# W2 kept in DRAM as bf16, weights gathered in halves, lists and tokens one place further ahead

### What does this kernel compute?

```python
x = x + _layernorm(attn(_layernorm(x), Wq, Wk, Wv, Wo))        # 16 heads, causal, position bias
x = x + _layernorm(ffn(x, ...))

def _L0_ffn_ref(x, ln_g, ln_b, rW, rb, W1, b1, W2, b2):        # E = 8 experts, top 2
    z = _layernorm(x, ln_g, ln_b)
    probs = jax.nn.softmax(jnp.einsum('bth,he->bte', z, rW) + rb, axis=-1)
    topv, topi = jax.lax.top_k(probs, TOP_K)
    mask = jnp.sum(jax.nn.one_hot(topi, E, dtype=probs.dtype) * topv[..., None], axis=-2)
    w = mask / jnp.maximum(jnp.sum(mask, axis=-1, keepdims=True), 1e-08)
    hid = jax.nn.gelu(jnp.einsum('bth,ehf->btef', z, W1) + b1, approximate=False)
    outs = jnp.einsum('btef,efh->bteh', hid, W2) + b2
    return x + jnp.sum(outs * w[..., None], axis=2)
```

### What was edited?

W2 of experts 1 to 7 is cast once to a bf16 copy in DRAM (`w2b`), in 56 direct DMAs of 32 rows, one every 5 steps of attention. Weight gathers take halves of a matrix in place of quarters; those of W2 read the bf16 copy. All b1 rows are loaded at the start into `b1a`, and VectorE picks those of each place with a one-hot product and a sum, so there is no b1 gather. Lists have a buffer for each place and are gathered 4 places ahead (before: 3), z rows 3 places ahead (before: 2) with 4 buffers (before: 3). GpSimd's order in the loop changes with it.

```diff
-    w1_in = din("w1", [E * 4 * 128, 4096], F32)
-    w2_in = din("w2", [E * 4 * 128, 4096], F32)
-    b1_in = din("b1h", [E * 128, 16], F32)
+    w1_in = din("w1", [E * 2 * 128, 8192], F32)
+    w2_in = din("w2", [E * 2 * 128, 8192], F32)
+    b1_in = din("b1h", [128, E * 16], F32)
+    w2b = dscr("w2b", [(E - 1) * 2 * 128, 8192], BF16)
...
+                if it >= 16 and (it - 16) % 5 == 0 and ncast < 56:
+                    e.wait_ge(s_sc, 2 * it + 1)
+                    r0 = 32 * ncast
+                    e.dma_start(out=w2b[r0:r0 + 32, :], in_=w2_in[256 + r0:288 + r0, :], max_dma_last_dim=8192
+                                ).then_inc(s_cw, 16)
+                    ncast += 1
...
             def z_gather(p):
-                e.wait_ge(s_li, p + 1)
-                if p >= 3:
-                    e.wait_ge(s_t, 2 * (p - 2))
+                e.wait_ge(s_li, max(p - 2, 1))
+                if p >= 4:
+                    e.wait_ge(s_t, 2 * (p - 3))
...
             def w_gather(p, q):
                 h = p % 2
                 if p >= 2:
-                    if q < 4:
-                        e.wait_ge(s_h, 16 * (p - 2) + 4 * (q + 1))
-                    else:
-                        e.wait_ge(s_m2, 16 * (p - 2) + 4 * (q - 3))
-                src = w1_in if q < 4 else w2_in
-                col = (1 + q % 4) * NPL + p
-                dst = W1s[h] if q < 4 else W2s[h]
-                e.indirect_dma_start(out=dst[:, (q % 4) * 4096:(q % 4 + 1) * 4096], out_offset=None, in_=src,
+                    e.wait_ge(s_h if q < 2 else s_m2, 16 * (p - 2) + 8 * (q % 2 + 1))
+                src = w1_in if q < 2 else w2b
+                col = (1 + q) * NPL + p
+                dst = W1s[h] if q < 2 else W2s[h]
+                e.indirect_dma_start(out=dst[:, (q % 2) * 8192:(q % 2 + 1) * 8192], out_offset=None, in_=src,
                                      in_offset=bass.IndirectOffsetOnAxis(idx[:, col:col + 1], 0),
...
-            for p in range(3):
+            for p in range(4):
                 list_gather(p)
             e.wait_ge(s_zs, 16 * 16)
             z_gather(0)
-            b1_gather(0)
             b2_gather(0)
             z_gather(1)
...
-            for q in range(8):
-                w_gather(1, q)
-            b1_gather(1)
+            w_gather(1, 0)
+            w_gather(1, 1)
+            e.wait_ge(s_cw, 16 * 56)
+            w_gather(1, 2)
+            w_gather(1, 3)
             b2_gather(1)
-            for p in range(NPL + 1):
-                if p + 3 < NPL:
-                    if p >= 3:
-                        e.wait_ge(s_y, p - 2)
-                    list_gather(p + 3)
-                if p + 2 < NPL:
-                    z_gather(p + 2)
-                    b1_gather(p + 2)
+            z_gather(2)
+            for p in range(NPL):
+
+                if p + 4 < NPL:
+                    list_gather(p + 4)
                 if p >= 1:
                     y_scatter(p - 1)
-                    if p + 1 < NPL:
-                        b2_gather(p + 1)
                 if p + 2 < NPL:
-                    for q in range(8):
-                        w_gather(p + 2, q)
+                    w_gather(p + 2, 0)
+                    w_gather(p + 2, 1)
+                if p + 3 < NPL:
+                    z_gather(p + 3)
+                if 1 <= p < NPL - 1:
+                    b2_gather(p + 1)
+                if p + 2 < NPL:
+                    w_gather(p + 2, 2)
+                    w_gather(p + 2, 3)
+            y_scatter(NPL - 1)
...
+            for lo, hi in ((0, 12), (12, NPL)):
+                m = hi - lo
+                e.tensor_tensor(ap(b1t, 0, [[128, m], [8, 16], [1, 8]]), ap(oneh, 8 * lo, [[8, m], [0, 16], [1, 8]]),
+                                ap(b1a, 0, [[0, m], [1, 16], [16, 8]]), ALU.mult)
+                e.drain()
+                r = e.reduce_sum(b1p[:, 16 * lo:16 * hi], ap(b1t, 0, [[8, 16 * m], [1, 8]]), axis=AX)
+                e.drain()
+            r.then_inc(s_b1, 1)
```

More of the change, by code:

```diff
@@ L234, in build_core_program @@
         dat = vt("dat", [128, 8], F32, CB + 2752)
+        b1a = vt("b1a", [128, 128], F32, CB + 2816)
         xh = [vt("xh%d" % i, [128, 1024], F32, (148 + 4 * i) * KB) for i in range(4)]
@@ L257, in build_core_program @@
         zg = [vt("zg%d" % i, [128, 2048], BF16, (164 + 4 * i) * KB) for i in range(3)]
+        zg.append(vt("zg3", [128, 2048], BF16, 192 * KB))
         zT = [vt("zTa", [128, 2048], BF16, 176 * KB), vt("zTb", [128, 2048], BF16, 180 * KB)]
[L259 to L262, removed]
+        b1p = vt("b1p", [128, 16 * NPL], F32, 186 * KB)
+        lst = vt("lst", [128, 4 * NPL], F32, 187 * KB + 512)
+        toki = vt("toki", [128, 2 * NPL], I32, 188 * KB)
+        oneh = vt("oneh", [128, 8 * NPL], F32, 188 * KB + 256)
+        b1t = vt("b1t", [128, 12 * 128], F32, 196 * KB)
+        idx = vt("idx", [128, 6 * NPL], I32, 189 * KB)
         fst = vt("fst", [128, 16 * 20], F32, 190 * KB)
@@ L279, in build_core_program @@
         tokf = cst[:, 65:81]
+        enum = cst[:, 81:89]
         PB = [es.enter_context(nc.psum_tensor("pb%d" % i, [128, 512], F32)) for i in range(8)]
@@ L315, in build_core_program @@
         s_idx = sem("s_idx")
-        s_wf = [[sem("s_wf%d_%d" % (h, q)) for q in range(8)] for h in range(2)]
-        s_ls = [sem("s_ls%d" % i) for i in range(6)]
+        s_wf = [[sem("s_wf%d_%d" % (h, q)) for q in range(4)] for h in range(2)]
+        s_ls, s_lq = sem("s_ls"), [sem("s_lq0"), sem("s_lq1")]
+        s_b1a, s_b1 = sem("s_b1a"), sem("s_b1")
+        s_cw = sem("s_cw")
         s_li = sem("s_li")
-        s_zg = [sem("s_zg%d" % i) for i in range(3)]
-        s_b1 = [sem("s_b1%d" % i) for i in range(3)]
+        s_zg = [sem("s_zg%d" % i) for i in range(4)]
         s_b2 = [sem("s_b20"), sem("s_b21")]
@@ L347, in _ @@
             e.dma_start(out=xr[:, :], in_=x_in[512:640, :]).then_inc(s_x, 16)
+            e.dma_start(out=b1a[:, :], in_=b1_in).then_inc(s_b1a, 16)
             e.dma_start(out=tab, in_=tab0_in).then_inc(s_dd, 16)
@@ L412, in wqk @@
                 e.dma_start(out=WK[:, dc * 1024:(dc + 1) * 1024], in_=wk_in[:, dc, :]).then_inc(s_wk[dc], 16)
-            last_w = e.to_reg(E * 512 - 1)
+            last_w = e.to_reg(E * 256 - 1)
+            last_w2 = e.to_reg((E - 1) * 256 - 1)
             last_b2 = e.to_reg(E - 1)
@@ L424, in first_w1 @@
             def first_w1(q):
-                e.dma_start(out=W1s[0][:, q * 4096:(q + 1) * 4096], in_=w1_in[q * 128:(q + 1) * 128, :]
-                            ).then_inc(s_wf[0][q], 16)
+                e.dma_start(out=W1s[0][:, q * 4096:(q + 1) * 4096],
+                            in_=w1_in[q // 2 * 128:q // 2 * 128 + 128, q % 2 * 4096:q % 2 * 4096 + 4096]
+                            ).then_inc(s_wf[0][q // 2], 16)
             def first_w2(q):
-                e.dma_start(out=W2s[0][:, q * 4096:(q + 1) * 4096], in_=w2_in[q * 128:(q + 1) * 128, :]
-                            ).then_inc(s_wf[0][4 + q], 16)
+                e.dma_start(out=W2s[0][:, q * 4096:(q + 1) * 4096],
+                            in_=w2_in[q // 2 * 128:q // 2 * 128 + 128, q % 2 * 4096:q % 2 * 4096 + 4096]
+                            ).then_inc(s_wf[0][2 + q // 2], 16)
             it_c3 = GRP[24][2]
+            ncast = 0
             for it in range(NIT + 6):
@@ L471, in list_gather @@
             def list_gather(p):
-                e.indirect_dma_start(out=lst[p % 6][:, :], out_offset=None, in_=tab4,
-                                     in_offset=bass.IndirectOffsetOnAxis(idx[:, p:p + 1], 0)).then_inc(s_ls[p % 6], 16)
+                e.indirect_dma_start(out=lst[:, 4 * p:4 * p + 4], out_offset=None, in_=tab4,
+                                     in_offset=bass.IndirectOffsetOnAxis(idx[:, p:p + 1], 0)
+                                     ).then_inc(s_ls if p < 4 else s_lq[p % 2], 16)
             def z_gather(p):
-                e.wait_ge(s_li, p + 1)
-                if p >= 3:
-                    e.wait_ge(s_t, 2 * (p - 2))
+                e.wait_ge(s_li, max(p - 2, 1))
+                if p >= 4:
+                    e.wait_ge(s_t, 2 * (p - 3))
                 for i in range(2):
-                    e.indirect_dma_start(out=zg[p % 3][:, i * 1024:(i + 1) * 1024], out_offset=None, in_=zd,
-                                         in_offset=bass.IndirectOffsetOnAxis(toki[p % 6][:, i:i + 1], 0)).then_inc(s_zg[p % 3], 16)
-            def b1_gather(p):
-                if p >= 3:
-                    e.wait_ge(s_ge, 16 * (p - 2))
-                e.indirect_dma_start(out=b1s[p % 3][:, :], out_offset=None, in_=b1_in,
-                                     in_offset=bass.IndirectOffsetOnAxis(idx[:, 6 * NPL + p:6 * NPL + p + 1], 0)).then_inc(s_b1[p % 3], 16)
+                    e.indirect_dma_start(out=zg[p % 4][:, i * 1024:(i + 1) * 1024], out_offset=None, in_=zd,
+                                         in_offset=bass.IndirectOffsetOnAxis(toki[:, 2 * p + i:2 * p + i + 1], 0)
```

(73 more changed lines are left out.)

1 line of the change is left out of this document (removed).

### Where does the old version spend its time?

One profiled execution on the slowest core, in us unless ns is written; L12 is line 12 of the kernel. 1 busy time (PEld: TensorE's weight loads), 2 busy tenths in 40 slices (PEclk: granted clock), 3 DMA queues, 4 the chain that ended last, 5 costly groups with the idle time before them and its releaser, 6 DMA issues.

```text
span 1660.8 us, 26630 instructions; the slowest of 8 cores (1533.9 to 1660.8 us)
## 1 busy us (share of the span) xinstructions
PE 1284.0 (77%) x8163; PEld 649.2 (39%) x8163; DVE 573.1 (35%) x1316; ACT 602.0 (36%) x1600; POOL 407.5 (25%) x400
## 2 busy tenths in 40 slices
PE   0959898889989799217888889888887888888920
PEld 0313332223323233104555556555554555555610
DVE  3365765674445444601111112112111111112128
ACT  0225665656678576402122122112221222112317
POOL 2000000000000000142444443544344444444100
PEclk9979999899989899658898899998898989989975
DMA  9820112131364618449862999792882963492497
GB/s 182 136 52 14 52 56 81 45 77 52 44 112 44 108 49 107 176 80 186 176 118 46 167 217 174 136 177 40 147 153 44 194 115 49 97 196 39 114 277 293
DMA packets 66052, 191.94 MB, mean 116 GB/s; under 512 B 25440, under 2 KB 27984, under 8 KB 56528
## 3 DMA queue, kind: packets, MB, share of 16 engines
q0 software_dynamic: 47136, 125.14, 43.4%
q1 hardware_dynamic: 18784, 65.10, 12.8%
HBM read 462.74 MB, written 55.24 MB: 312 GB/s over the span
## 4 chain that ended last, share of the span: by engine, by line
PE 64%; issue 8%; DMA 8%; DVE 6%; another core or an unknown queue 5%; DVEq 4%; ACT 4%; SPq 0%; ACTq 0%; POOL 0%; POOLq 0%
PE pb L759 22%; PE pb L772 19%; PE pb L577 6%; PE pb L633 4%; PE pb L660 4%; PE pb L586 3%; DMA x1d<-xt 2%; PE pb L596 2%; PE pb L665 2%; ACT hT L895 2%; DVEq L914 2%; DMA zd<-zt 2%; DMA xr<-x 1%; DMA rwf<-rw 1%
## 5 line engine op out<-in xcount | busy, mean ns | idle before, releaser
L895 ACT ACTIVATE hT<-pb,b1s 128x256 bf16<-128x256 f32 x368 | 172.5, 474 | 647.1 <-PE pb L759 546.5
L818 ACT ACTIVATE slab<-pb 128x512 bf16<-128x512 f32 (+3 forms) x896 | 315.6, 471 | 202.3 <-PE pb L633 187.2
L759 PE MATMUL pb<-zTa,W1a 128*128 128x256 bf16 x1536 | 197.4, 289 | 78.7 <-ACT hT L895 58.3
L759 PE MATMUL pb<-zTb,W1b 128*128 128x256 bf16 x1408 | 186.5, 296 | 59.0 <-ACT hT L895 38.8
L759 PEld LDWEIGHTS pb<-zTa,W1a 128*128 128x128 bf16 x1536 | 148.5, 103 | 128.0 <-issue 93.9
L759 PEld LDWEIGHTS pb<-zTb,W1b 128*128 128x128 bf16 x1408 | 139.7, 105 | 106.4 <-issue 72.1
L772 PE MATMUL pb<-W2a,hT 128*128 128x512 bf16 x768 | 167.7, 379 | 0.0
L660 PE MATMUL pb<-slab,VS 128*64 128x512 bf16 (+3 forms) x640 | 126.6, 380 | 36.5 <-DVE slab L1076 34.2
L772 PE MATMUL pb<-W2b,hT 128*128 128x512 bf16 x704 | 153.7, 379 | 0.0
L459 POOL DMA_INDIRECT tab<-dat,posi x24 | 24.3, 1014 | 517.0 <-DVE posi L1001 513.8
L665 PE MATMUL pb<-slab,FS 128*64 128x512 bf16 (+3 forms) x640 | 119.4, 361 | 0.0
(11 more groups left out here) (228 smaller groups left out, 1437.6 us busy)
## 6 DMA issues: line engine op xcount, KB each, us to landing
x1f<-x1d SPq DMA_DIRECT2D x4, 2048.0 KB, 26.6
accf<-accd SPq DMA_DIRECT2D x8, 1024.0 KB, 13.0
y<-accf SPq DMA_DIRECT2D x16, 512.0 KB, 2.6
xt<-x SPq DMA_DIRECT2D x14, 512.0 KB, 4.3
x1d<-xt SPq DMA_DIRECT2D x14, 512.0 KB
xr<-x SPq DMA_DIRECT2D x13, 512.0 KB, 4.0
accd<-at SPq DMA_DIRECT2D x12, 512.0 KB
W2a<-w POOLq DMA_DIRECT2D x4, 1024.0 KB
```

Of the source, the lines that this page charges most:

```text
L759: r = e.matmul(PB[4 + fc % 2][:, 0:256], W1s[h][:, w0:w0 + 128], zT[h][:, cc * 256:(cc + 1) * 256], start=(cc == 0), stop=(cc == 7))
L818: r = e.activation(slab[it % 4][:, hp * 512 + a0:hp * 512 + a1], PB[2 * (it % 2) + hp][:, a0:a1], AF.Exp, bias=float(bias), scale=0.125)
L895: e.activation(hT[:, fc * 256:(fc + 1) * 256], PB[4 + fc % 2][:, 0:256], AF.Gelu, bias=b1s[p % 3][:, fc:fc + 1], scale=1.0).then_inc(s_ge, 1)
```

### How fast was the old version?

| | us |
|---|---|
| median of 3 runs | 1657.93 (1652.67 to 1669.98) |
| profiled execution, its time | 1662.59 |
| profiled execution, span of the slowest core (core 1) | 1660.8 |
| spans of all cores | 1533.9 to 1660.8 |
| TensorE matmuls busy | 1284.0 (77% of the span) |
| ScalarE busy / VectorE busy / GpSimd busy | 602.0 / 573.1 / 407.5 |
| chain that ended last: TensorE / issue / DMA | 64% / 8% / 8% |
| queue of GpSimd (software): packets, MB, share of 16 engines | 47136, 125.14, 43.4% |

### What was predicted before the run?

It took TensorE to be on the chain throughout the expert part, 832 us for 23 places against a floor of 660 us; -57 - 8 + 1 + 15 = -49 us gave 1609 us, range 1560 to 1665.

### Did it help?

The edit saved 2.8% of the run time.

| | before | after |
|---|---|---|
| median of five runs, us | 1655.07 | 1610.87 |
| ratio | | 0.972, 95% interval 0.968 to 0.976 |
| last writes of the token table issued, mean of cores 4 to 7, us | 688.8 | 814.1 |
| from there to the first W2 matmul, the same cores | 57.0 | 62.6 |
| first W2 matmul to the end of the last, cores 4 to 7 | 727.4 | 646.6 |

The kernel is 2.8% faster. In some executions of any of these kernels the cores of one die run some per cent longer than usual, and the ratios leave such executions out, but the profiled one of after (1644.18 us, where three others took 1606.85 to 1610.87 us) is one of them: there core 1 took 1642 us against 1597 to 1609 us in those three, while cores 4 to 7 (1588 to 1602 us) are as long as in those (1582 to 1607 us), so attention is compared on these cores.

A forecast was written before the change was run, and what follows sets the result against it.

The forecast's parts named there:

- A third of the 172 us above the floor goes.: Expert part: 832 us against 660 us for 23 places without more transfers; fewer requests and halved W2 reads save 57 us.
- 2 to 4 us: W1 half: size of the pieces in which TensorE waits, 69 us for ScalarE and 29 us for issue in 650 us.
- The change halves what a W2 switch reads.: Expert part: W2 switches read half as much; no term of its own, counted with fewer requests in the -57 us.
- The casts fit: +15 us.: Attention: casts take 169 us of all sixteen engines over some 500 us at DMA share 0.33; later loads and stores +15 us.
- The start gives 8 us back, and a fourth list gather costs 1.: Start of expert part: first biases without a gather cut 23 us in the chain by perhaps 8; extra list gather +1.
- The strongest way to the other side: Casts delay x loads and x1d stores beyond their saving, ScalarE stalls stay: 1690 us; chance of over 1% slower 0.17.

### Why the time came out as forecast, and the steps did not

The forecast was 1609 us, the measured median 1610.87 us. The total was right by luck, as two errors cancel: the gain in the expert part was sized at 57 us, and the cost of the casts in attention at 15 us. In the profiled execution the stretch from first to last W2 matmul (below: the places) became 146 us shorter on core 1, the slowest, and 131 us on the average of its die, and attention became 125 us longer on the four cores of the other die. That execution was 33 us longer than the median, and core 1 was one of its long cores, so 146 and 125 do not add up to the 44 us that the kernel gained.

**The main cause of the measured time.** On one die of the chip (the slow die: the same four cores in the runs of one chip, but not on every chip), GpSimd's row of requests in the W1 half of a place stalled the exchange between TensorE and ScalarE, for 1.5 us on average and up to 4.4 us on core 1, and the granted clock fell after it. The change moves the z and b2 gathers into the W2 half and drops the b1 gather. That order alone, with bytes and number of requests as before, took the kernel from 1641 to 1589 us on one chip and by a ratio of 0.972 on another (95% interval 0.964 to 0.981), which is as much as the whole change gained. On the chip with the 1589 us, core 1's span was 1625 to 1640 us before and 1535 to 1553 us with the order alone, and TensorE waited there 8 us in 500 for ScalarE and issue, against 76 in the kernel before, traced on the first chip. The spans of the slow die on the chip with the 1589 us, average of four cores, show what the rest of the change is worth: the order 48 us; halves of a matrix, no b1 gather and gathers further ahead another 26 us; the bf16 copy with its casts takes back 47 of these 74. So the change is faster by its order, and its costliest part, the casts, works against it.

**"A third of the 172 us above the floor goes."** The floor was 23 places at 28.7 us. The place of the loss, the W1 half where GpSimd issues its row, was right; the term was mis-sized: 146 of 172 us went on core 1. The step took the requests' number (15 to 10 a place) as the measure. With four tiny gathers of 2 KB each put back in the W1 half of the kernel that has the order alone, the places of the slow die went from 735 to 808 us; put in the W2 half, to 772 us. So the place of a request counts at least as much as its number, and the stall needs hardly any bytes. The pieces of waiting were also smaller than the "2 to 4 us" of the forecast: 69.0 us in 49 pieces and 29.3 us in 18, 1.5 us each, the longest 4.4.

**"The change halves what a W2 switch reads."** True, and worth something of its own, which the forecast did not price: on the cores without stalls, the copy alone brought the places from 727 to 662 us (two chips), as TensorE had waited there 41 to 59 us in 500 for z rows, and with the copy at most 8. On the slow die the copy alone has 736 us where before had 793; as these are two chips, and before was 28 us shorter on the second, no more than some 30 us of this is surely the copy's.

**"The casts fit: +15 us."** This step failed. It compared the room in the DMA share (0.33) with the bytes and took the gathers' rate for the casts. The 7168 packets of the 56 casts took 323 us of all sixteen engines in the trace of core 1, where 169 were reckoned; and the DMA share in the middle of attention reached 0.79, not the 0.67 that the sum gives. Beyond the rate, attention depends on prompt landing: SyncE waits for each block's stores before it loads the next tile, and on one chip those waits went from 158 us without the casts to 308 us with them. With the casts left out and W2 gathered as f32, attention returned to its old length (684 us; 789 us with casts of larger packets on the same chip), and the kernel took 1562 us where the change with those casts took 1595. So the casts cost 105 us of attention on that chip and 125 us on the first. Packets eight times as long changed the end of attention by 7 us.

**"The start gives 8 us back, and a fourth list gather costs 1."** On the slow die this was about right in size. From the token table's last writes to the first W2 matmul, the profiled execution of the change has 6 to 9 us less on cores 0, 2 and 3, nothing less on core 1 (75.2 us, 75.8 before), and 4 to 8 us more on cores 4 to 7. On another chip the average of the slow die is 71.8 us with the copy alone, which keeps the old order and the b1 gathers, 65.8 us with the new order in the loop alone, and 58.9 us with the change and larger cast packets. So part of what came back is the order's, and what the missing b1 gather gave was not measured by itself.

**The strongest way to the other side** was that the casts cost more than they save while the stalls stay, 1690 us. This is what the copy alone does (1708 us, ratio 1.043). The change escaped it by the order of the requests, which the forecast never priced by itself.

What stays open is why a row of requests delays the exchange between two other engines, and why on one die only. The runs show that it needs neither z rows nor bytes, and that it is much smaller where the row is short: nine requests in a row stood beside a pause of ScalarE of 4.0 us, five beside pauses of at most 1.3 us. It is smaller too where the requests leave beside the W2 matmuls, whose 64 wait for no hand-over, but half of the loss is left there. Within the slow die the cores with odd numbers lost most: on one chip before took 1625 to 1640 us on cores 1 and 3 and 1550 to 1572 us on cores 0 and 2. The runs do not show what is shared.

### What carries over to other kernels?

Where two engines hand small pieces to each other (here 8 matmuls, one activation), try to keep rows of GpSimd requests out of that phase, and put them beside long runs of matmuls that wait for nobody; here the order in the program was worth more than the number or the bytes. Before moving transfers into a phase because its DMA share is low, look for stores or loads that someone waits for in turn: each of them gets longer, and the phase pays in latency. And when a change has several parts, run it without its costliest part: here that was 33 us faster than the nearest twin that kept it.

### What did the runs show of the hardware that was not expected?

- One die of each chip ran the kernel before 3 to 5% longer (median of its cores) at nearly the same mean clock (0.905 and 0.913 on the first), and it was not the same die on every chip. Core 1 took 1625 to 1640 us on one chip and 1511 to 1527 us on another with the same data. With the requests reordered its places take the same on either kind of die (mean of cores 0 to 3: 726 and 725 us).
- Four requests of 2 KB a place in the W1 half cost 73 us over the places on the slow die, and 8 us on the other.
- DRAM-to-DRAM casts of 1 MB read and 0.5 MB written took the sixteen engines 5.3 us each with packets of 4096 bytes, and 5.5 us with packets of 32768 bytes, on core 1 of one chip; on another it was 5.8 us with packets of 4096 bytes.
